# Prologue: later weights loaded by ScalarE's queue, scratch writes ahead of them, the wait for the mask writes placed behind the modulation's coefficients

## The diff under test

Three things. SyncE issues only the first scan block's weights (with the modulation's) and then goes on to the writes to scratch. The other weights, 14 loads, are issued by ScalarE after its two exponentials and before it waits for the start of the loop. VectorE's wait for the three mask writes, with the clearing of mb, moves from ahead of the modulation's additions to behind the coefficients. What the loop waits for stays as it is.

```diff
--- before.py
+++ after.py
@@ -1865,7 +1865,7 @@
                 segment(eng, e, k)
 
 
-        DVE_READY = 5
+        DVE_READY, later = 5, []
         SMALLS = 16 * 8
         block = ctx.enter_context(nc.Block())
 
@@ -1886,10 +1886,11 @@
                              (w_dt[l][DTR + 2 * NS:DTR + 2 * NS + 1, :], a["b_dt"][l:l + 1, :])]
             loads[1] += [(w_out[l][:, :, :], a[f"w_out{l}"].rearrange("(k p) n -> p k n", p=P)) for l in range(2)]
             loads[1] += [(w_att[w][:, :, :], a[f"w_{w}"].rearrange("(k p) n -> p k n", p=P)) for w in w_att]
-            for part in range(2):
-                for dst, src in loads[part]:
-                    sp.dma_start(dst, src).then_inc(loaded[part], 16)
-                total_loads.append(16 * len(loads[part]))
+            for dst, src in loads[0]:
+                sp.dma_start(dst, src).then_inc(loaded[0], 16)
+            total_loads.append(16 * len(loads[0]))
+            later.extend(loads[1])
+            total_loads.append(16 * len(later))
             sp.wait_ge(p_taps, 1)
             for l in range(2):
                 sp.dma_start(taps_dram[l], taps_stage[l][:, 0:len(ON_PE), :]).then_inc(taps_out, 16)
@@ -1963,6 +1964,8 @@
             nc.scalar.activation(c_act, c_raw, ACT.Silu).then_inc(p_act, 1)
             for l in range(2):
                 nc.scalar.activation(a_neg[:, l, :], col(f"m{l}_A_log", 0, IC * NS), ACT.Exp).then_inc(p_act, 1)
+            for dst, src in later:
+                act.dma_start(dst, src).then_inc(loaded[1], 16)
             act.wait_ge(p_dve, DVE_READY)
             act.wait_ge(taps_out, 32)
             all_iterations(act, "act")
@@ -2038,8 +2041,6 @@
                     nc.vector.tensor_scalar(diag_d[:, l, c, :], ident[:, :], col(f"m{l}_D", c), None, ALU.mult)
             dve.wait_ge(p_act, 3)
             nc.vector.tensor_scalar(a_neg[:, :, :], a_neg[:, :, :], -1.0, None, ALU.mult)
-            dve.wait_ge(masks_out, 48)
-            nc.vector.memset(mb[:, :].bitcast(F32), 0.0)
             nc.vector.memset(small[:, :], 0.0)
             dve.wait_ge(bias_in, 48)
             for k in range(5):
@@ -2064,6 +2065,8 @@
                     nc.vector.scalar_tensor_tensor(out=coef[:, j + DC, :], in0=modT[:, j, :],
                                                    scalar=col(norm[site][1], c), in1=modT[:, j + DC, :],
                                                    op0=ALU.mult, op1=ALU.add)
+            dve.wait_ge(masks_out, 48)
+            nc.vector.memset(mb[:, :].bitcast(F32), 0.0)
             for k in range(AHEAD + 1):
                 ins = nc.vector.memset(da[k][:, :, :, 0:1], 0.0)
             ins.then_inc(p_dve, 1)
```

## The program it belongs to

```python
# c: (32, 512). One such product for each of the four blocks, 2560 columns in all
mod = silu(c) @ W_ada + b_ada
shift, scale, gate = split(mod, 3)
h = layernorm(x, gamma, beta) * (1 + scale) + shift
h = h[:, perm]
y = mamba(h, W_in, conv_w, conv_b, W_xp, W_dt, b_dt, A_log, D, W_out)   # a scan over 256 steps
x = x + gate * y[:, inv_perm]
# then attention with a row mask, a second mamba, linear attention with a key mask
```

## The kernel as it stood

| | |
|---|---|
| median of 3 runs | 5254.92 us (5250.87 to 5263.99) |
| profiled execution, its own time | 5271.6 us |
| span of its profile | 5269.9 us |
| granted TensorE clock, mean | 0.907 of full speed |
| busy: TensorE, VectorE, ScalarE, GpSimd | 84%, 88%, 63%, 77% of the span |

### Profiler output for the unedited kernel

The page is one execution under the profiler, slowest core; times in us unless marked ns, Lnnn a source line. Parts: engine busy times, 40 slices in busy tenths (PEclk is TensorE's granted clock), DMA queues, the critical chain, the costliest instruction groups (busy, mean ns, idle before and its releaser), DMA issues.

```text
span 5269.9 us, 54869 instructions
## 1 busy us (share of the span) xinstructions
PE 4424.5 (84%) x16792; PEld 2410.3 (46%) x16792; DVE 4659.3 (88%) x4552; ACT 3297.2 (63%) x5598; POOL 4054.6 (77%) x2840
## 2 busy tenths in 40 slices
PE   5688888888888888988888898888889888888765
PEld 2344445444444544444454454444444444444433
DVE  3885899989999998999999999999999999897573
ACT  3455576666766666676766666666667676665352
POOL 2864887878888787888878788887878788786472
PEclk8778899989999998998989999999999899898777
DMA  5753676667767676776767677676766667675361
GB/s 192 241 193 127 228 250 219 240 220 244 244 232 245 221 241 219 244 245 222 247 215 244 225 249 241 226 254 211 245 235 240 231 235 258 206 242 182 106 227 55
DMA packets 355050, 1164.53 MB, mean 221 GB/s; under 512 B 39347, under 2 KB 79330, under 8 KB 354758
## 3 DMA queue, kind: packets, MB, share of 16 engines
q1 hardware_dynamic: 309388, 1105.98, 61.4%
q10 hardware_dynamic: 45370, 55.04, 3.3%
HBM read 1140.78 MB, written 20.10 MB: 220 GB/s over the span
## 4 chain that ended last, share of the span: by engine, by line
DVE 44%; PE 28%; issue 14%; ACT 7%; DMA 3%; POOL 3%; ACTq 0%; DVEq 0%; POOLq 0%; SPq 0%
DVE hw L1241 23%; DVE ps L1227 11%; PE ps L1483 4%; PE ps L1128 4%; PE ps L900 4%; PE ps L1343 2%; ACT da L1177 2%; PE ps L909 2%; DMA bs<-bc_scratch 2%; PE ps L1510 2%; DVE mx L1603 2%; ACT L776 2%; POOL hw L1259 2%; DVE stats L826 1%; PE ps L1426 1%
## 5 line engine op out<-in xcount | busy, mean ns | idle before, releaser
L1259 POOL TENSOR_TENSOR hw<-hw,cs 128x1024 f32<-128x1024 f32 x1024 | 2414.2, 2358 | 519.4 <-DVE hw L1241 474.5
L1241 DVE TENSOR_TENSOR_SCAN hw<-da,ps 128x1024 f32<-128x1024 f32 x1024 | 2335.4, 2281 | 27.0 <-PE ps L1128 5.5
L1177 ACT ACTIVATE da<-dt,a_neg 128x510 f32<-128x510 f32 x2048 | 1331.0, 711 | 236.4 <-DVE hw L1241 233.9
L1266 POOL TENSOR_TENSOR hw<-hw 128x512 f32<-128x512 f32 x1024 | 1298.5, 1268 | 69.6
L1227 DVE TENSOR_TENSOR ps<-ps,bs 128x1024 f32<-128x1024 f32 x1024 | 1257.0, 1228 | 68.5 <-DMA bs<-bc_scratch 34.3
L1128 PE MATMUL ps<-hw,ident 128*128 128x512 f32 x2048 | 1150.8, 665 | 64.6 <-POOL hw L1266 64.2
L1128 PEld LDWEIGHTS ps<-hw,ident 128*128 128x128 f32 x2048 | 399.7, 211 | 477.3 <-issue 306.3
L900 PE MATMUL ps<-hT,w_in 128*128 128x512 f32 x1024 | 525.2, 644 | 92.0 <-DVE dt L1088 56.5
L1578 ACT ACTIVATE pts<-ps 128x512 f32<-128x512 f32 x512 | 278.6, 592 | 348.7 <-PE ps L1510 348.7
L776 ACT ACT_TABLE_LOAD x345 | 442.6, 1283 | 6.1
L1483 PE MATMUL ps<-k,q 32*128 32x256 f32 x2048 | 353.1, 470 | 93.9 <-DVE mx L1603 80.9
(11 more groups left out here) (180 smaller groups left out, 5283.1 us busy)
## 6 DMA issues: line engine op xcount, KB each, us to landing
bs<-bc_scratch SPq DMA_DIRECT2D x1024, 512.0 KB, 4.9
cs<-bc_scratch SPq DMA_DIRECT2D x1024, 512.0 KB, 3.7
taps<-taps_scratch SPq DMA_DIRECT2D x32, 512.0 KB, 7.0
xhat<-in_x ACTq DMA_DIRECT2D x16, 512.0 KB, 4.0
gate<-gates_scratch ACTq DMA_DIRECT2D x64, 128.0 KB, 5.8
x_b<-in_x ACTq DMA_DIRECT2D x16, 512.0 KB, 10.3
x_scratch<-x_b ACTq DMA_DIRECT2D x16, 512.0 KB, 3.4
x_c<-x_scratch ACTq DMA_DIRECT2D x16, 512.0 KB, 6.2
```

Of the source, the lines that this page charges most:

```text
L1177: ins = nc.scalar.activation(da[q % (AHEAD + 1)][:, k, :, 1:S], dt_[:, c, :].rearrange("p (b s) -> p b s", b=GB)[:, :, 1:S], ACT.Exp, scal ...
L1241: nc.vector.tensor_tensor_scan(tile[:, :, :].rearrange("p n t -> p (n t)"), da[s % (AHEAD + 1)][:, :, :, :].rearrange("p n b s -> p (n b s)"),
L1259: nc.gpsimd.tensor_tensor(tile[:, :, :], tile[:, :, :], cs[s % C_RING][:, :, :], ALU.mult)\
L1266: nc.gpsimd.tensor_tensor(tile[:, 0, :], tile[:, 0, :], tile[:, 1, :], ALU.add)\
```

## Forecast, written ahead of the run

VectorE, waiting 23.76 us for the mask writes, was taken to bound the first 62 us. The first group would start at 43.5 to 44 us instead of 61.9: 5254.9 - 18 = 5237 us, range 5226 to 5251.

## Measured

About level: a run takes 0.42% less time than it did.

| | before | after |
|---|---|---|
| median | 5255.54 us (5250.81 to 5273.55, 7 runs) | 5238.08 us (5223.26 to 5249.88, 7 runs) |
| profiled execution, its own time | 5271.6 us | 5229.95 us |
| span of its profile | 5269.9 us | 5227.9 us |
| first group starts, in the profile | 61.92 us | 40.25 us |

The ratio of after to before is 0.9958 with a 95% interval of 0.994 to 0.9976. That is 22.1 us less by the ratio (12.6 to 31.5), 17.5 us less by the medians.

A forecast was written before the change was run, and what follows sets the result against it.

The forecast's parts named there:

- TensorE runs on from 28 us: Modulation in the prologue: fourth and fifth block at 3.60 us each end at 35.2 us; 5.87 us later, coefficients at 41.1 us.
- The fifth block of weights can be late without harm: Prologue loads: it landed at 24.4 us and is needed at 31.6, so a few microseconds of delay cost nothing.
- The masks near 43 us: Mask writes in the prologue: SyncE's queue ends near 43 us, so the first group starts at 43.5 to 44 us.
- a wait of two or three microseconds behind the coefficients: VectorE in the prologue: the wait for the masks moves behind the coefficients and still costs two or three microseconds.
- the drain of SyncE's queue: Loads from 17.2 us: 4.4 MB up to the masks, at an even share of about 340 GB/s, need 26 us.
- no wait left: Upper end of the gain at the first group's start: 20.8 us if VectorE no longer waits for the masks.
- The gain stays to the end: Everything behind the first group's start is the same chain of groups, so the 18 us gain should stay.
- The rival of the prediction: Long loop: the shifted start worsens clock or transfers and eats the gain and more, 5262 us; slower had chance 0.03.

## Afterwards

### Why the prediction was right, and the term that was mis-sized

The prediction said 5237 us, 18 us less; the median is 5238.08 us, 17.5 us less, or 22.1 us less by the ratio of the runs (12.6 to 31.5). That the median came within 1 us is partly luck: the first group started 21.7 us earlier and not 18, and with an interval of 9 us to either side the time can't tell 18 from 22 us.

**The main cause.** Before the change VectorE stood 23.76 us, from 22.8 to 46.5 us, in front of clearing one tile, because the mask writes that had to land first were queued behind all weights; TensorE's fourth and fifth block of the modulation stood behind VectorE. The change takes both away, and the first group starts at 40.25 instead of 61.92 us, 21.7 us earlier. This was forecast, and the runs show it. The two parts alone moved the start by 15.1 us (only the wait behind the coefficients; 0.9975 of the time before) and 7.7 us (only the order of the transfers; 0.9984). They meet different parts of one delay: the first lets the modulation run under the transfers but must still wait for the masks until 46.4 us, 7.28 us of idle VectorE; the second brings the masks at 38.4 us but leaves 15.6 us of modulation behind them. With both, nothing in the modulation waits for a transfer once TensorE has begun, and the modulation's own chain sets the start.

**TensorE runs on from 28 us.** The prediction had the fourth and fifth block at 3.60 us each, ending at 35.2, and the coefficients at 41.1 us. TensorE ended at 30.47 + 3.60 = 34.1 us and the first group started at 40.25. The step was right. Of the 1.1 us by which TensorE was earlier, 0.5 is that it began sooner in this execution (at 14.64 instead of 15.13 us, when the small inputs had landed), 0.3 is a shorter first block (5.69 instead of 5.95 us), and 0.3 is that blocks follow each other every 3.43 us where one takes 3.60. The clearing of mb, for which the prediction added nothing in its new place, took 0.3 us back.

**The fifth block of weights can be late without harm.** This was right: it took 23.3 us to land instead of 19.4, beside the second queue, and was there at about 28 us, two microseconds before its use.

**The masks near 43 us: this is the step that missed.** The prediction kept a wait of two or three microseconds behind the coefficients. There was none: the last mask write landed at 39.8 us, 0.1 us before the last coefficient was written. The term was the drain of SyncE's queue, put at 4.4 MB at half of 340 GB/s, which is 26 us. In the trace that queue moved 4.60 MB between 17 and 40 us, 55% of 8.43 MB, which is 200 GB/s and 23 us: a little more data than forecast, at a clearly higher rate. The engines together moved 366 GB/s and not 340, and the queues did not share them evenly by bytes. So the start moved by 21.7 us, 0.9 more than the 20.8 that the prediction gave for "no wait left", for the small terms above. ScalarE also began to issue at 14.3 us and not at 17.2: the first issue went out ahead of the two exponentials that stand before it in the program, which ran from 15.90 us. By 17 us its queue had moved 0.92 MB against 0.91 before the change, so that cost nothing yet.

What the queues shared evenly was the number of packets. Between 22 and 34 us SyncE's queue moved 1529 packets and ScalarE's 1528, but 2.79 MB and 1.34 MB, because SyncE's packets held 1.8 KB in the mean and ScalarE's 0.9 KB. With the wait put back ahead of the modulation and the queues left as in the change, the same stretch has 1577 packets and 1576. The Trainium skill, "DMA: Bandwidth & Descriptors", section "Queues, rings and completion order", says that each DMA engine takes turns between the queues it has work for, a packet at a time. The trace agrees for this stretch; outside it the counts differ (474 against 275 from 17 to 22 us, 381 against 726 from 34 to 39 us), the latter as SyncE's queue runs out. So the share of bytes has to be forecast from the sizes of the packets.

**The gain stays to the end.** That was an argument from the structure of the kernel, and the runs bear it out: with the changed kernel's start held back by 46.6 us it took 5281.34 us, 43.3 us more by the medians. The rival of the prediction, that the shifted loop loses its clock or its transfers and eats the gain, did not appear: in the changed kernel and the four variants of it that were run, the time followed the start within its interval, and the mean granted clock of the changed kernel's executions (0.906 to 0.915) lay where it had before (0.904 to 0.915).

**What the second queue gave: nothing that could be measured.** With the later weights on SyncE's queue, behind the mask writes, and the wait moved, the kernel took 5234.33 us, 0.9959 of the time before against 0.9958, and its masks landed at 32.0 us, earlier than with two queues. The order of the transfers did the work, together with the moved wait; ScalarE's queue was only one way to get small writes ahead of 4930 KB of weights. The Trainium skill, "DMA: Bandwidth & Descriptors", section "Issuing engines are not separate DMA queues", has all issuing engines' transfers interleave on the same 16 DMA engines. The traces agree: 366 GB/s with two queues and 368 with one, in the same 23 us.

### What to carry to other kernels

A short write that something waits for should be issued ahead of the megabytes that nobody needs yet; here it was 96 KB behind 4930 KB, and the issue order on a single queue was enough. Two queues on the same engines did not share the bytes evenly but the packets, so a queue of small packets gets less of the rate. When a wait is moved behind other work, ask where the thing waited for will land by then: moved alone, this one still cost 7.28 us, and only with the order of the transfers changed too did it vanish. In a prologue that the rest of the kernel follows strictly, microseconds of the start are microseconds of the total, so the start of the first group, read from one trace, tells the parts of a change apart more sharply than the total time does: the intervals of the times here are 6 to 10 us to either side. It has a scatter of its own; TensorE's first product began between 13.8 and 15.1 us in the six traces.

### What the runs showed of the hardware that was not expected

- Two loaded queues shared the engines by the number of packets and not by bytes: 1529 against 1528 packets, 2.79 against 1.34 MB, from 22 to 34 us of the changed kernel. The total did not gain from the second queue (366 against 368 GB/s).
- An operation of VectorE that waits for the semaphore of the one before cost 0.39 us from start to start where one takes 0.27 us (120 clearings of a 128x256 tile in 46.88 us).
- A gap of 12.33 us on TensorE, in which its granted clock fell to 0.50 (1.2 GHz), made the next block take 5.41 us instead of 3.60, so a wait ahead of TensorE costs a little more than its length.
